# Gathering every tile of the first layer on GpSimd instead of fetching one tile in 64 row by row from SyncE

## The edit

The single rows, their buffers, semaphores and the VectorE branch that added them are gone; GpSimd gathers 8 tiles in every chunk, and VectorE adds every chunk with one instruction. Beside that, each register that is used in a wait is first passed through a maximum with zero, which is an instruction on the engine that waits.

```diff
+        def at_least_zero(engine, value, most):
+
+            reg = engine.alloc_register(engine_name(engine) + "_low")
+            engine.reg_alu(reg, value, 0, ALU.max)
+            bounded = engine.snap(reg, min_val=0, max_val=most)
+            engine.free_register(reg)
+            return bounded
...
-            def single_rows(k, lo):
-                for r in range(lo, lo + SR, SL):
-                    for e, row in enumerate(load(sp, flat_at, k * P + r, SL, [N - 1] * SL)):
-                        sp.dma_start(single[r + e:r + e + 1, k, :], table0[bass.ds(row, 1), :]
-                                     ).then_inc(single_in[k], 16)
...
             with sp.Fori(0, NC // IS - 1) as i:
                 for u in range(0, IS, 2):
                     edges_after(i * IS + u, u // 2 % 2)
                     if u % RS == RS - 2:
                         index_after(i * IS + (u + 2 - RS), u // RS)
-                    single_step(i, u)
...
                 pool.sem_inc(gathers_begun, 1)
-                gather(rows[:, u % RS], table0, index[:, u], rows_in[u % RS], ST if u % RS == SU else tiles)
+                gather(rows[:, u % RS], table0, index[:, u], rows_in[u % RS], tiles)
...
-                return [(values[g * GS:(g + 1) * GS], values[SC + g]) for g in range(GC)], values[SC + GC:]
+                free = [at_least_zero(pe, values[SC + g], NPAIR) for g in range(GC)]
+                more_of, before_of = values[SC + GC:]
+                return ([(values[g * GS:(g + 1) * GS], free[g]) for g in range(GC)],
+                        [more_of, at_least_zero(pe, before_of, NC * MAXWIN)])
...
-                act.wait_ge(step_done, needed)
+                act.wait_ge(step_done, at_least_zero(act, needed, SC + NSTEP))
...
                 n, before, first = values
+                before = at_least_zero(dve, before, NC * MAXWIN)
...
-                if u % RS != SU:
-                    dve.wait_ge(rows_in[u % RS], rounds * (16 * T))
-                    nc.vector.tensor_tensor(by_bank, by_bank, into, ALU.add).then_inc(add_done, 1)
-                else:
-                    k = u // RS % 2
-                    dve.wait_ge(rows_in[SU], rounds * (16 * ST))
-                    nc.vector.tensor_tensor(by_bank[:, 0], by_bank[:, 0], into[:, 0], ALU.add)
-                    nc.vector.tensor_tensor(by_bank[:, 1, 0:TH - 1], by_bank[:, 1, 0:TH - 1], into[:, 1, 0:TH - 1],
-                                            ALU.add)
-                    dve.wait_ge(single_in[k], (i + (u // IS + 1)) * (16 * P))
-                    nc.vector.tensor_tensor(by_bank[:, 1, TH - 1], by_bank[:, 1, TH - 1], single[:, k, :], ALU.add
-                                            ).then_inc(add_done, 1)
+                dve.wait_ge(rows_in[u % RS], rounds * (16 * T))
+                nc.vector.tensor_tensor(by_bank, by_bank, into, ALU.add).then_inc(add_done, 1)
```

More of the change, by code:

```diff
@@ L54 @@
 IS = 16
[L55 to L58, removed]
 NC = -(-E // (CE * NS)) * NS
@@ L151, in gnn_kernel @@
         rel_x = sb("rel_x", [P, T])
-        single = sb("single", [P, 2, D])
-        single_at = sb("single_at", [1, 2, P], I32)
         win_step = sb("win_step", [P, MAXWIN])
@@ L319, in gnn_kernel @@
         rows_in = [sem(f"rows_in{u}") for u in range(RS)]
-        single_at_in = [sem(f"single_at_in{k}") for k in range(2)]
-        single_in = [sem(f"single_in{k}") for k in range(2)]
-        singles_begun = sem("singles_begun")
         x_index = [sem(f"x_index{h}") for h in range(2)]
@@ L513, in _ @@
                     index_after(c + 2 - RS, 0)
[L514 to L517, removed]
             with sp.If(fast_of(sp) > 0):
@@ L836, in last_sums @@
                 last.then_inc(sum_done, 1)
-                more_sums(0, u, *load(pe, flat_tail, (c + 1) * 3, 2, [MAXWIN, NC * MAXWIN]))
+                more_of, before_of = load(pe, flat_tail, (c + 1) * 3, 2, [MAXWIN, NC * MAXWIN])
+                more_sums(0, u, more_of, at_least_zero(pe, before_of, NC * MAXWIN))
             with pe.Fori(0, NC // NS - 1) as i:
@@ L925, in _ @@
                         more_of, before_of = load(pe, flat_tail, c * 3 + 3, 2, [MAXWIN, NC * MAXWIN])
+                        before_of = at_least_zero(pe, before_of, NC * MAXWIN)
                         pe.wait_ge(x_rows[u], (i + 1) * (16 * T))
```

## The computation

```python
def layer0(x, src, dst, edge_attr):            # h = x after layernorm and relu
    ea = edge_attr @ W_edge.T + b_edge
    msg = relu(x[src] + ea)
    aggr = segment_sum(msg, dst, num_segments=6250)
    h = relu(((1 + eps) * x + aggr) @ W1.T + b1)
    return h @ W2.T + b2
def layer1(feat, src, dst, W, b):
    m = relu(feat[src]) + 1e-7
    a = softmax of m over the edges of each dst
    return (feat + segment_sum(a * m, dst)) @ W + b
h = relu(layernorm(x)); x = x + layer0(h, src, dst, edge_attr_96)
h = relu(layernorm(x)); x = x + layer1(h, src, dst)
```

## Where the time went without the edit

| | |
|---|---|
| median time | 3771.37 us |
| span of the profiled execution | 3745.7 us |
| instructions | 53780 |
| busy: PE / PEld / DVE / ACT / POOL | 54% / 42% / 50% / 20% / 46% |
| first and last start of L681, the edge matmuls of the chunk loop | 161.6 and 3124.7 us |
| L600 into `rows_buf`, the gathers of the loop | x1539, 957 ns mean |
| L483, single rows from SyncE | x3072, 0.4 KB each |

### Profiler output for the unedited kernel

One profiled execution on the slowest core, in us unless ns is written; L12 is line 12 of the kernel. 1 busy time (PEld: TensorE's weight loads), 2 busy tenths in 40 slices (PEclk: granted clock), 3 DMA queues, 4 the chain that ended last, 5 costly groups with the idle time before them and its releaser, 6 DMA issues.

```text
span 3745.7 us, 53780 instructions
## 1 busy us (share of the span) xinstructions
PE 2023.7 (54%) x11221; PEld 1581.1 (42%) x11222; DVE 1889.7 (50%) x4571; ACT 762.1 (20%) x1322; POOL 1711.0 (46%) x1796
## 2 busy tenths in 40 slices
PE   2455546454554444545545545554455457577787
PEld 1244434343443343434334434443344346355455
DVE  6565545454554454545545545454445468233333
ACT  3000001111121122222222223232333335000000
POOL 5355544544444444544544454445444520444442
PEclk7677667677766776777667767676777677788788
DMA  4122222222222222323323333233122222554553
GB/s 121 27 56 59 65 60 69 68 71 69 73 75 74 75 77 78 80 77 82 86 77 82 83 87 85 77 95 87 46 54 55 55 49 87 200 175 155 167 167 129
DMA packets 157600, 323.38 MB, mean 86 GB/s; under 512 B 71077, under 2 KB 111839, under 8 KB 143219
## 3 DMA queue, kind: packets, MB, share of 16 engines
q1 hardware_dynamic: 33482, 153.14, 13.6%
q0 software_dynamic: 60864, 99.55, 12.3%
q10 hardware_dynamic: 63014, 68.51, 5.3%
HBM read 247.65 MB, written 73.38 MB: 86 GB/s over the span
## 4 chain that ended last, share of the span: by engine, by line
SPq 44%; issue 34%; PE 13%; another core or an unknown queue 2%; DVE 2%; DMA 1%; ACT 1%; DVEq 0%; ACTq 0%
SPq L483 35%; PE ps L867 9%; SPq L382 5%; SPq L383 2%; SPq L440 1%; PE ps L877 1%; PE ps L797 1%; PE ps L681 1%; PE ps L702 1%; DVE zone L1395 0%; ACT ps L1012 0%; PE ps L668 0%; PE ps L890 0%; DMA zone<-edge_t 0%
## 5 line engine op out<-in xcount | busy, mean ns | idle before, releaser
L600 POOL DMA_INDIRECT rows_buf<-table,index x1539 | 1472.7, 957 | 1561.4 <-DVE ps L1358 566.8
L797 PE MATMUL ps<-zone,planes 128*128 128x400 f16 x2352 | 660.5, 398 | 1021.0 <-DVE zone L1395 453.9
L1009 ACT ACTIVATE features_buf<-ps 128x800 f16<-128x800 f32 x392 | 327.8, 836 | 2276.6 <-PE ps L797 1187.8
L681 PE MATMUL ps<-wet,zone 128*128 128x96 f32 x3136 | 596.4, 355 | 357.0 <-DMA zone<-edge_t 332.3
L681 PEld LDWEIGHTS ps<-wet,zone 128*128 128x128 f32 x3136 | 596.3, 272 | 430.0 <-issue 232.6
L797 PEld LDWEIGHTS ps<-zone,planes 128*128 128x128 f16 x2352 | 263.3, 112 | 1216.8 <-issue 1159.1
L1395 DVE TENSOR_SCALAR zone<-iota_c,planes 128x400 f16<-128x400 int16 x2352 | 649.3, 330 | 59.9 <-issue 48.8
L1358 DVE TENSOR_TENSOR ps<-ps,rows_buf 128x768 f32<-128x768 f32 x171 | 164.9, 965 | 698.7 <-PE ps L681 357.3
L668 PE MATMUL ps<-onehot,features_buf 128*96 128x128 f32 x3120 | 470.0, 297 | 69.0 <-issue 68.8
L1157 DVE TENSOR_TENSOR onehot<-ps,dstf 128x1024 f32<-128x1024 f32 x196 | 237.9, 1214 | 472.5 <-remote 436.2
L668 PEld LDWEIGHTS ps<-onehot,features_buf 128*96 128x96 f32 x3120 | 427.7, 185 | 91.9 <-issue 78.8
(11 more groups left out here) (187 smaller groups left out, 809.6 us busy)
## 6 DMA issues: line engine op xcount, KB each, us to landing
zone<-edge_t SPq DMA_DIRECT2D x98, 768.0 KB
counts<-features_buf ACTq DMA_DIRECT2D x288, 200.0 KB
single<-table SPq DMA_DIRECT2D x3072, 0.4 KB
rows_buf<-counts SPq DMA_DIRECT2D x24, 1600.0 KB
rows_buf<-table,index POOLq DMA_INDIRECT x1539
planes<-counts SPq DMA_DIRECT2D x12, 1600.0 KB
table<-planes SPq DMA_DIRECT2D x5, 840.0 KB
final<-residual ACTq DMA_DIRECT2D x48, 48.0 KB
```

Of the source, the lines that this page charges most:

```text
L600: nc.gpsimd.indirect_dma_start(out=into[:, t, :], out_offset=None, in_=table, in_offset=bass.IndirectOffsetOnAxis(ap=at[:, t:t + 1], axis= ...
L681: last = nc.tensor.matmul(ea_ps[:, half, (t % TH) * D:(t % TH + 1) * D], edges[:, u, t * P:(t + 1) * P], wet[:, :], start=True, stop=True)
L797: nc.tensor.matmul(count_ps[:, bass.ds(banks[k], WC)], row_hot[:, u % 2, g * GS + k, :], pair_hot[:, g * GS + k, :], start=False, stop=Fal ...
L1009: nc.scalar.activation(count_out[:, k], bank, ACT.Copy, accum_out=row_sum[:, bass.ds(p, 1)]).then_inc(moved, 1)
```

## A guess before measuring

Without SyncE's single rows, GpSimd and VectorE in step at 13.2 us a chunk were to bound the loop. Sums of 385 us by pace and 431 us by idle time gave about 410 us less: 3360 us, range 2850 to 3480 us.

## On the chip

Run time went down by 8.7%.

The kernel after takes 3442.5 us (median of 5 runs, 3426.78 to 3444.59) against 3771.37 us before: a ratio of 0.9127, 95% interval 0.91 to 0.9155, so 329 us less. The prediction said 3360 us and 410 us less, within a range of 2850 to 3480 us.

A forecast was written before the change was run, and what follows sets the result against it.

The forecast's parts named there:

- This step of the prediction: Chunk loop: waits run through SyncE, whose queue and unexplained issue time hold 78% of the span, single rows alone 35%.
- The late indices, 471 us: GpSimd in the chunk loop: idle 471 us for indices, 23 times about 20 us each, all taken off the loop.
- The step of 13.2 us: Chunk loop: GpSimd and VectorE go in step without SyncE, adds 13.2 us apart, so 196 chunks take 2590 us.
- The rival at 10.0 us a chunk: Chunk loop: SyncE's late edge columns set 13.2 us, so it goes at GpSimd's 10.0 us, near 2770 us; one in five.
- The small terms: Chunk loop costs: 24 more gathers on GpSimd give back 30 us; register instructions for the maximum with zero 10 us or less.
- 385 us by the pace: Chunk loop: at 13.2 us a chunk 196 chunks take 2590 us, 385 us less than the loop's 2975 us.
- 431 us by idle time: Chunk loop: the sum by idle time, with 471 us off, 30 us for gathers and 10 us for register instructions.
- The way to the other side: Chunk loop: SyncE fills time lost anyway to GpSimd and VectorE, index stops become other waits, about 3810 us; slower 0.09.

## Afterwards

### Why the prediction held, and where its sum was off

**The cause.** The 329 us come from SyncE. It had 128 transfers of one row to start for every eight chunks, kept the edge columns and the indices of the other engines waiting behind them, and set the pace at 15.2 us a chunk. With half as many transfers, each putting one row into two partitions, and the single-row mechanism otherwise in place, the kernel took 3362.46 us against 3840.79 us for the kernel before beside it, a ratio of 0.875; the change itself has 0.9127. The chain of waits shows it too: SyncE's queue held 44% of the span before and 0% after. This step of the prediction was right.

**The late indices, 471 us.** The prediction took all of GpSimd's waiting for indices off the loop. With GpSimd loading them itself and SyncE's single rows kept, those waits are gone and the kernel took 3637.27 us, 230 us less than the same kernel with SyncE's index loads (3866.88 us). The kernels without single rows took 3430 to 3446 us, so this is about half of what removing the rows brings. The rest goes with late edge columns: TensorE waited 506 us for them with GpSimd's own index loads, 332 us in the kernel before, and not at all after. No run took those waits away alone. As a sum of idle time the term of 471 us was too large. GpSimd's idle time before the gathers of the loop fell by 354 us, from 1561 to 1207 us: 79 us of the 471 came back as waits for VectorE's adds (566.8 and 88.1 us on two lines before, 734.0 us after) and 38 us as idle time between gathers that nothing explains (435.3 and 473.3 us). VectorE's waits before the adds show where the adds lost time: those without a known cause rose from 376 us (292.8 and 83.2 us) to 512 us, and those that ended with a prompt signal of the edge matmuls fell from 394 us to 27 us.

**The step of 13.2 us.** The prediction read from the trace that adds stand 13.2 us apart without SyncE's part in it, and gave 2590 us for 196 chunks. The loop now takes 2640 us, 13.5 us a chunk. The number was right within 2%, but it was carried over from the trace and its reason was not seen, so it held without its explanation. The prediction described GpSimd and VectorE as going in step, although eight slots of rows lie between them and the rows in question had landed long before. What VectorE waits for is TensorE. While GpSimd runs gathers back to back, TensorE's semaphore updates reach the others late, by 4.7 us at the median for the edge matmuls (153 cases), and by 0.01 us when it doesn't gather (43 cases). Most of these updates (120 of the 132 that are over 0.5 us late) come through after the run of gathers has ended, 1.7 us behind it at the median. An add that is released then frees a slot, and the next run of gathers begins: 1.8 + 9.7 + 1.7 us is the step of 13.2 us. Where an add slips through during the run, GpSimd runs two chunks without a gap, and the others stand for some 14 us. That happens 26 times after. From the start of a run of two chunks to the next run 28.7 us pass on the mean, and 13.1 us with a run of one, so the 26 cost some 60 us by estimate (26 x (28.7 - 2 x 13.2)), about the 50 us by which the loop missed 2590 us; 33 of the 195 gaps between chunks are of 20 to 25 us.

**Shown by a wait.** With one wait added on GpSimd, for the rows of the last chunk to land before the next gathers, the kernel took 3221.81 us against 3429.86 us for the kernel after beside it. If GpSimd's own work had set the pace, a wait could not have helped: the pace fell to 12.7 us a chunk, below the 13.2 us that the prediction took for a bound, and the loop started 53 us earlier. So unbroken gathers cost time in the kernel after; that they do it by delaying TensorE's signals rests on the recorded updates. With a third of the count matmuls' signals the kernel took 3446.45 us and the signals were as late, 4.8 us for the edge matmuls: it is not their number but the gathers that hold them.

**The rival at 10.0 us a chunk.** The prediction gave one chance in five that the step of 13.2 us came from SyncE's late edge columns and would go to GpSimd's pace. After the change no edge matmul waits for columns, and the pace is 13.5 us. The step was there in both kernels, with the edge matmuls' signals late by 5.0 us before and 4.7 us after, so it did not come from the columns.

**The small terms.** The maximum with zero, held at 10 us or less, costs 14 to 30 us when it is added alone (ratio 1.0058, 1.0037 to 1.0079). The 24 gathers more, held at 30 us, show as 17 us more of GpSimd's busy time in the loop (1472.7 to 1489.9 us) and as a part of the 38 us between gathers.

**The sum.** The forecast of 410 us less stood between two sums, 385 us by the pace and 431 us by idle time. The first lacks 50 us because a chunk takes 13.5 us and not 13.2 us, and 12 us because the loop before was taken as 2975 us, where 2963 us lie between the first and the last start of its edge matmuls: that leaves 323 us, what the loop gained. The second lacks the 117 us of idle time that came back, which leaves 314 us. Measured are 329 us.

**The way to the other side.** The prediction's way to a slower kernel was that SyncE only fills time that the loop loses anyway to GpSimd and VectorE. A part of it was sound, as 117 of the 471 us did turn into other idle time. But with half the transfers the kernel took 12.5% less time, so SyncE was the limit.

**What stays open.** Why gathers hold TensorE's updates and not, at the median, VectorE's or ScalarE's (0.01 us late in the same trace) is not shown by any run. The Trainium skill, SBUF — State Buffer, section "SBUF: two separate sides", tells of the opposite direction: while VectorE runs an operation in a two-port mode, GpSimd is locked out and can't write its descriptors. The trace may show a little of it. The gathers of a run start 1.25 us apart at the median in every kernel, whether VectorE works or not. But in the kernel after 69 of the 1563 gathers of the loop take over 1 us, and VectorE was at work during every one of them, against 959 of the other 1494; what they take over 0.94 us is 15 us in all. No run shows which of VectorE's operations do it. Nor is it shown why SyncE starts its single rows more slowly beside gathers (1.17 us on the mean, 0.47 us without). Nor was it tried why the kernel with half the transfers has hardly a run of two chunks, and with it why it took 3362 us where the kernel with no single rows took 3430 and 3443 us in other groups of runs.

### What to carry to other kernels

An engine that issues many tiny transfers can delay every other load in its program: count its transfers per turn of the loop and look at what stands behind them, not at the bytes. When a consumer waits for something "unknown" that its producers finished long ago, set the recorded semaphore updates against the ends of the instructions; a median of 0.01 us in one state and 4.7 us in another shows where to look, and a run that changes only that state, as the wait did here, tests it. Long unbroken runs of gathers on GpSimd can cost more than a gap in them: here a wait for the last rows, once a chunk, took 6% off.

### What the runs showed that was not expected

TensorE's signals came a median of 2.3 to 5.0 us late beside gathers, at most 15.5 us for the sums of the kernel after as recorded, and six updates of step_done then came within 0.17 us. A ring of five buffers between VectorE and TensorE ran at the pace of these signals: 13 matmuls took 24 us beside unbroken gathers and 4.3 us with the wait. SyncE's single rows started every 0.47 us on the mean while no gathers ran and every 1.17 us beside them. And the kernel before, bound by that queue, took 3771, 3792 and 3841 us in three groups of runs, while the kernel after took 3443 and 3430 us in two.
